# Layer-0 MLP placed in the block of the attention's second half, its buffers laid over the attention's inputs

### Which function is being tuned?

```python
def _wkv_scan(r, k, v, w):                     # layer 0 attention: 16 heads of 8
    def step(state, inp):
        r_t, k_t, v_t, w_t = inp
        state = state * jnp.exp(w_t)[..., None] + k_t[..., None] * v_t[..., None, :]
        o_t = jnp.einsum('bhkv,bhv->bhk', state, r_t)
        return (state, o_t)
...
def fp4_quant_dequant(x):                      # blocks of 16 along the last dim
    scale = jnp.maximum(jnp.max(jnp.abs(xb), axis=-1, keepdims=True) / 6.0, 1e-12)
    idx = jnp.searchsorted(_MID, jnp.abs(xb / scale))
    q = _GRID[idx] * jnp.sign(xn) * scale
...
gate = fp4_linear(x, w_gate)                   # layer 0 MLP, 128 -> 352 -> 128
y = fp4_linear(x, w_up)
return fp4_linear(jax.nn.silu(gate) * y, w_down)
...
h = _layernorm(x) * (1 + ca) + sa
x = x + ga * _L0_attn_ref(h, ...)
h = _layernorm(x) * (1 + cb) + sb
x = x + gb * _L0_ffn_ref(h, ...)
h = _layernorm(x) * (1 + ca) + sa              # layer 1, with its own mod
x = x + ga * _L1_attn_ref(h, ...)
h = _layernorm(x) * (1 + cb) + sb
x = x + gb * _L1_ffn_ref(h, ...)               # top-1 of 32 experts, plus a shared one
```

### What does the change do?

The stage `mlp0` goes. Its work stands in the same block as the attention's second half, now `attention0_out_mlp0`, with no barrier between. Each engine's list is written out for the seam: layer norm and quantisation of MLP blocks 0 and 1 stand among the last scan pairs and the tails of attention blocks 6 and 7, whose last residuals stand in the first two rounds of the MLP's loop. The MLP's buffers lie in columns of the five attention inputs (r, k, v, g and w) that are no longer read by then, so the expert weights can't be loaded there meanwhile: their loads move to `attention1`, one eighth behind each copy of a block of X on the same queue. PSUM banks are dealt out anew (the gathered sum to bank 4, r to banks 5 and 6). ScalarE loads the table for SiLU, the one for logarithm and exponential again for the last block's guess, and the one for SiLU once more.

```diff
-def attention0_out(nc, a, k, bank, inp, X, spare, r_rows):
+def attention0_out_mlp0(nc, a, k, bank, inp, X, spare, r_rows):
...
-        V, R = (k["psum"][:, 0:2, :], k["psum"][:, 2:4, :]), k["psum"][:, 4:6, :]
-        O, XB = bank[6], bank[7]
+        V, R = (k["psum"][:, 0:2, :], k["psum"][:, 2:4, :]), k["psum"][:, 5:7, :]
+        O, XB = bank[4], bank[7]
...
+        READS = nth(NG - NQ)
+        level, half = sb("level", [P, P]), sb("half", [P, TILES])
+        ss, nrstd = sb("ss", [P, 2, TILES]), sb("nrstd", [P, 2, TILES])
+        within = lambda n, o, w: inp[n][:, o:o + w]
+        HF = TILES * FF
+        hid, hidq = within(RR, 0, HF), within(RR, HF, HF)
+        hidT = within(VV, 0, 3 * BLK).rearrange("p (c t) -> p c t", c=3)
+        xhat, h, hq = (within(VV, (3 + i) * BLK, BLK) for i in range(3))
+        hqT, junk = within(GG, 0, BLK), within(GG, BLK, BLK)
+        sg = within(WW, 0, 2 * FF).rearrange("p (t f) -> p t f", t=2)
+        nq, nh = HF // QBLK, BLK // QBLK
+        small = lambda i, n: within(WW, 2 * FF + i, n)
+        quant_h = Quantise({"am": small(0, nh), "sc": small(nh, nh), "inv": small(2 * nh, nh),
+                            "xn": within(GG, 2 * BLK, BLK), "ex": within(GG, 3 * BLK, BLK)}, BLK, hq)
+        quant_hid = Quantise({"am": small(3 * nh, nq), "sc": small(3 * nh + nq, nq), "inv": small(3 * nh + 2 * nq, nq),
+                              "xn": within(KK, 0, HF), "ex": within(KK, HF, HF)}, HF, hidq)
+        f_level, f_half = sem("mlp_level_made"), sem("mlp_half_set")
+        f_xt, f_ss, f_ve, f_rstd, f_xhat, f_xht, f_h, f_ht = (sem(n) for n in (
...
+        XT, XH, H, DOWN = bank[5], bank[6], bank[0], bank[7]
+        G, U, TURN = k["psum"][:, 1:3, 0:FF], k["psum"][:, 3:5, 0:FF], bank[1:4]
...
+                def norm_rstd(j):
+                    pool.wait_ge(f_ss, j + 1)
+                    if j >= 2:
+                        pool.wait_ge(f_xhat, j - 1)
+                    pool.tensor_scalar(ss[:, j % 2, :], ss[:, j % 2, :], 1.0 / D, LN_EPS, ALU.mult, ALU.add).then_inc(f_ve, 1)
+                    pool.wait_ge(f_ve, j + 1)
+                    pool.tensor_tensor(nrstd[:, j % 2, :], ss[:, j % 2, :], half[:], ALU.pow).then_inc(f_rstd, 1)
...
-                for g in range(NG + 4):
+                for g in range(NG - 1):
...
+                norm_rstd(0)
+                read(NG - 2)
+                newton_error(NB - 2)
+                norm_rstd(1)
+                read(NG - 1)
+                newton_step(NB - 2)
+                tail_norm(NB - 2)
+                norm_rstd(2)
+                tail_gate(NB - 2)
+                norm_rstd(3)
+                newton_error(NB - 1)
                 newton_step(NB - 1)
                 tail_norm(NB - 1)
                 tail_gate(NB - 1)
+                for j in range(4, NB):
+                    norm_rstd(j)
             @block.tensor
...
+                def turn_x(j):
+                    if j == 0:
+                        pe.wait_ge(f_level, 1)
+                        pe.wait_ge(s_read, READS)
+                    else:
+                        pe.wait_ge(f_xhat, j)
+                    pe.wait_ge(s_X, j + 1)
+                    for t in range(TILES):
+                        mm = pe.matmul(XT[:, col(t)], X[:, j * BLK + t * P:j * BLK + (t + 1) * P], level[:], start=True, stop=True)
+                    mm.then_inc(f_xt, 1)
...
+                def turn_h(j):
+                    pe.wait_ge(f_h, j + 1)
+                    if j:
+                        pe.wait_ge(f_hdiv, j)
+                    else:
+                        pe.wait_ge(s_st, NG - 1)
...
+                def gate_up(j, p):
+                    if p == 0:
+                        pe.wait_ge(f_hqT, j + 1)
+                        if j >= 2:
+                            pe.wait_ge(f_hidT, (j - 1) * 3)
+                    if j or p:
+                        pe.wait_ge(f_hid, j * 2 + p)
+                    else:
+                        pe.wait_ge(s_st, NG)
...
+                def down(j):
+                    if j:
+                        pe.wait_ge(f_X, j)
+                    else:
+                        pe.wait_ge(s_X, NB)
...
-                tail_out(NB - 1)
+                    if g == NG - 3:
+                        turn_x(0)
+                    if g == NG - 2:
+                        turn_xhat(0)
+                        turn_x(1)
+                turn_h(0)
+                gather(NG - 2)
+                turn_xhat(1)
+                tail_turn(NB - 1)
+                gather(NG - 1)
+                turn_hq(0)
+                turn_h(1)
+                gate_up(0, 0)
+                turn_x(2)
+                gate_up(0, 1)
+                tail_variance(NB - 1)
+                turn_xhat(2)
+                turn_hq(1)
+                turn_h(2)
+                turn_x(3)
+                for j in range(NB + 1):
+                    if j + 1 < NB:
+                        gate_up(j + 1, 0)
+                    if j:
+                        down(j - 1)
+                    else:
+                        tail_out(NB - 2)
+                    if j + 3 < NB:
+                        turn_xhat(j + 3)
+                    if j + 2 < NB:
+                        turn_hq(j + 2)
+                    if j + 1 < NB:
+                        gate_up(j + 1, 1)
+                    if j == 0:
+                        tail_out(NB - 1)
+                    if j + 3 < NB:
+                        turn_h(j + 3)
+                    if j + 4 < NB:
+                        turn_x(j + 4)
+                    if j < NB:
+                        turn_hidden(j)
...
-                if not on_pool(NG - 1):
-                    read(NG - 1)
+                h_divided(0)
+                h_rounded(0)
                 tail_residual(NB - 3)
-                tail_residual(NB - 2)
-                tail_residual(NB - 1)
+                h_divided(1)
+                h_rounded(1)
+                hidden(0, 0)
+                hidden(0, 1)
+                largest(0)
+                h_divided(2)
+                for j in range(NB + 1):
+                    if j < NB:
+                        divided(j)
+                    if j + 2 < NB:
+                        h_rounded(j + 2)
+                    if j == 1:
+                        tail_residual(NB - 1)
+                    if j + 1 < NB:
+                        hidden(j + 1, 0)
+                    if j < NB:
+                        rounded(j)
+                    if j == 0:
+                        tail_residual(NB - 2)
+                    if j + 1 < NB:
+                        hidden(j + 1, 1)
+                    if j:
+                        residual(j - 1)
+                    if j + 1 < NB:
+                        largest(j + 1)
+                    if j + 3 < NB:
+                        h_divided(j + 3)
...
-                for g in range(NG + 4):
+                for g in range(NG - 2):
...
                 squares(0)
                 normalise(0)
+                guess(NB - 2)
                 modulate(0)
                 squares(1)
+                factor(NB - 2)
+                act.preload_act_table(ACT.Silu)
                 magnitude_h(0)
                 normalise(1)
                 modulate(1)
+                keep_x(NB - 1)
                 copy_hq(0)
-                squares(2)
+                keep_sum(NB - 1)
                 magnitude_h(1)
                 silu(0, 0)
+                squares(2)
+                weight(NB - 2)
                 normalise(2)
                 silu(0, 1)
                 modulate(2)
                 copy_hq(1)
+                act.preload_act_table_set("natural_log_exp_and_others")
+                guess(NB - 1)
+                act.preload_act_table(ACT.Silu)
                 squares(3)
                 magnitude_h(2)
                 normalise(3)
+                factor(NB - 1)
                 for j in range(NB + 1):
...
+                    if j == 0:
+                        weight(NB - 1)
...
+def attention1(nc, a, k, bank, X, experts):
...
-                bn.sp_copies(sp)
+                def load_experts(j):
+                    n = E // NB
+                    some = bass.ds(j * n, n)
+                    for name, o in (("gate", 0), ("up", FI)):
+                        sp.dma_start(experts[:, some, o:o + FI], a[f"L1_ffn_routed_{name}_w"][some].rearrange("e p i -> p e i")).then_inc(s_w, 16)
+                    for c in range(2):
+                        sp.dma_start(experts[:, some, 2 * FI + c * D:2 * FI + (c + 1) * D],
+                                      a["L1_ffn_routed_down_w"][some, c * P:(c + 1) * P, :].rearrange("e p n -> p e n")).then_inc(s_w, 16)
+                bn.sp_copies(sp, load_experts)
+                load_experts(NB - 2)
+                load_experts(NB - 1)
+                sp.wait_ge(s_w, NB * 64)
...
-            attention0_out(nc, a, k, bank, inp, X, arena[:, 5 * NTOK:], nc.dram_tensor("r_rows_dram", (P, NTOK), F32).ap())
```

(215 more changed lines are left out.)

308 lines of the change are left out of this document (6 added, 302 removed).

### What does the profiler show before the change?

How to read it: one execution, slowest core, us unless ns; L and a number is a source line. 1 busy time by engine, 2 the same in 40 slices (tenths; PEclk the granted TensorE clock), 3 DMA queues, 4 the chain that set the end, 5 groups by cost and what they waited for, 6 DMA issues and landing times. The chain is left out here.

```text
span 790.0 us, 9475 instructions
## 1 busy us (share of the span) xinstructions
PE 592.3 (75%) x2438; PEld 374.5 (47%) x2438; DVE 579.7 (73%) x1024; ACT 333.3 (42%) x734; POOL 291.3 (37%) x265
## 2 busy tenths in 40 slices
PE   3377758999986357787674899997687993999960
PEld 3222315545542134554343344442574563999960
DVE  7498958999993147999984899994688552555535
ACT  2244561345543344655331555551354221555530
POOL 4144444799986310100000110000233671666650
PEclk9998986999997577999986899998556996999995
DMA  6196015334430397000000000000100112233217
GB/s 159 54 173 96 0 57 182 102 113 134 120 120 27 104 327 208 0 1 2 0 0 27 14 27 14 0 0 0 54 27 1 44 50 69 77 93 99 75 39 212
DMA packets 69934, 57.26 MB, mean 72 GB/s; under 512 B 7328, under 2 KB 59008, under 8 KB 69888
## 3 DMA queue, kind: packets, MB, share of 16 engines
q1 hardware_dynamic: 50480, 43.02, 18.7%
q10 hardware_dynamic: 16336, 7.39, 5.3%
q0 software_dynamic: 3072, 6.31, 2.4%
HBM read 38.83 MB, written 14.73 MB: 68 GB/s over the span
## 5 line engine op out<-in xcount | busy, mean ns | idle before, releaser
L1986 POOL DMA_INDIRECT routed_rows_dram<-s_o,s_token x64 | 61.7, 963 | 47.4 <-issue 28.8
L846 DVE TENSOR_TENSOR_SCAN s_state<-arena,psum 128x1024 f32<-128x1024 f32 x32 | 73.1, 2284 | 0.8
L1899 PE MATMUL psum<-s_xT,s_w 128*128 128x128 f32 x512 | 69.5, 280 | 0.1
L169 POOL TENSOR_TENSOR s_n_rstd<-s_n_ve,s_n_half 128x4 f32<-128x4 f32 x24 | 25.9, 1079 | 115.7 <-DVE s_n_ve L165 115.7
L790 PE MATMUL psum<-s_prod,centre 128*128 128x512 f32 x128 | 64.1, 625 | 3.8 <-POOL s_prod L719 3.8
L1899 PEld LDWEIGHTS psum<-s_xT,s_w 128*128 128x128 f32 x512 | 63.9, 196 | 0.5 <-DVE s_w L1961 0.5
L719 POOL TENSOR_TENSOR s_prod<-s_rs,s_state 128x1024 f32<-128x1024 f32 x24 | 57.0, 2374 | 16.2 <-DVE s_state L846 16.2
L1375 PE MATMUL psum<-s_us,w_bc 128*128 128x512 f32 x128 | 57.7, 596 | 1.7 <-ACT s_th L1495 1.7
L623 PE MATMUL psum<-s_mixed,w 128*128 128x512 f32 x80 | 45.6, 710 | 14.8 <-DVE s_mixed L539 14.8
L768 PE MATMUL psum<-s_upper,pick 128*128 128x512 f32 x80 | 40.7, 509 | 15.1 <-DVE s_state L846 8.6
L1961 DVE COPY s_w<-arena 128x512 f32 x64 | 27.3, 427 | 29.6 <-issue 28.2
(11 more groups left out here) (245 smaller groups left out, 1437.1 us busy)
## 6 DMA issues: line engine op xcount, KB each, us to landing
s_rs<-r_rows_dram SPq DMA_DIRECT2D x48, 256.0 KB, 3.7
s_xt<-sorted_rows_dram SPq DMA_DIRECT2D x8, 516.0 KB, 4.0
arena<-L_ffn_routed_gate_w_dram SPq DMA_DIRECT2D x8, 512.0 KB, 7.3
arena<-n_L_ffn_routed_up_w_dram SPq DMA_DIRECT2D x8, 512.0 KB, 7.0
arena<-L_ffn_routed_down_w_dram SPq DMA_DIRECT2D x16, 256.0 KB, 6.6
s_xs<-X SPq DMA_DIRECT2D x12, 256.0 KB, 2.3
sorted_rows_dram<-empty ACTq DMA_DIRECT2D x1, 2128.5 KB, 31.2
s_x<-in_L_attn_x_dram SPq DMA_DIRECT2D x8, 256.0 KB, 3.0
```

Source lines behind the costliest of these rows:

```text
L846: dve.tensor_tensor_scan(flat(st[:, g % 3]), flat(decay[:, g // NQ % 2]), flat(V[g % 2]), 0.0, ALU.mult, ALU.add).then_inc(s_st, 1)
L1899: mm = pe.matmul(GU[n % 4][:, c * P:(c + 1) * P], w[:, n % 2, c * P:(c + 1) * P], xT[:, n % 2, :], start=True, stop=True)
L1986: pool.indirect_dma_start(routed_rows, bass.IndirectOffsetOnAxis(ap=token[:, g % 2, n % GROUP:n % GROUP + 1], axis=0), o[:, n % RING, :], ...
```

### What were the times without the change?

| what | value |
|---|---|
| median of 3 runs | 792.67 us (789.29 to 795.72) |
| profiled execution | 791.81 us, its span 790.0 us |
| TensorE busy | 592.3 us (75%) |
| VectorE busy | 579.7 us (73%) |
| ScalarE busy | 333.3 us (42%) |
| GpSimd busy | 291.3 us (37%) |

### What was expected?

Latency, not work, was taken to bound the seam, and VectorE the loop. The loop starting 24 us earlier, less 2 us for two residuals, nets 22 us off 792.7, given as 770.5 us, between 760 and 781.

### Faster or slower?

New time over old: 0.9727, so faster.

The changed kernel takes 771.34 us (median of 4 runs, 769.51 to 772.53) against 792.6 us for the kernel before beside it; the ratio is 0.9727, with a 95% interval of 0.9698 to 0.9757. The profiled execution has a span of 770.0 us, 20.0 us less than before.

What follows compares the result with a forecast made beforehand.

Steps and rivals of the forecast that it cites:

- The start of the chain: At the attention-MLP seam: the first centring product, needing only X of block 0, starts beside the scan beginning at 237.39 us.
- The length of the chain: First centring product to first hidden scales: 35.6 us alone, plus 8 us of ScalarE's tails for blocks 6 and 7.
- The cost in the loop: In the MLP's loop: two residuals of the attention's tail now stand in VectorE's list and cost about 2 us.
- the fixed lists hold each other up: Rival at the seam: gathers, tails and first down product wait in turn, about 802 us; slower by over 1% given 0.02.
- The loads: Expert loads moved into layer 1's attention, 12.6 MB at 93 GB/s over 135 us: copies of X in time, 0 us.

### Why was the prediction right in its time, and wrong in two of its terms?

**The main cause.** The attention's scans and the MLP's loop both keep VectorE busy; between the last scan and the loop VectorE had 45.7 us of waits: for the attention's last tails, for a barrier, and for the MLP's first layer norm and quantisation, one behind the other. The change runs the two chains beside each other; the waits fell to 16.6 us and the loop began 29.2 us earlier. With the changed kernel's buffers, banks and loads but each engine's list in the old order the kernel took 790.98 us, ratio 0.998 to the kernel before, against 771.34 us and 0.9727 for the changed one, and VectorE's waits there were back at 43.8 us: the interleaving of the lists is the gain.

**The start of the chain.** The prediction put the first centring product beside the scan at 237.4, one pair ahead of the last. It ran one pair earlier still, at 235.76, beside the scan that began at 234.47, where TensorE's list has it. Right in kind, 1.6 us off.

**The length of the chain.** It was to take 35.6 us as before and 8 us more for the tails of two blocks on ScalarE. It took 40.19 us, from 235.76 to 275.95, so 4.6 us more. Either more of the tails fitted into waits than was counted, or TensorE's higher clock (below) gave some of it back; no run parts the two. These two terms made the loop's start 29.2 us earlier where 24 were forecast.

**The cost in the loop.** This is the term that was mis-sized most. The prediction counted only VectorE's two residuals, 2 us. The loop grew by 9.2 us, from 122.7 to 131.9: the first round by 5.6, the second by 3.5. In the first round VectorE waits for ScalarE, whose list has the logarithm, the exponential and two table loads of 1.28 us of attention block 7 ahead of what VectorE needs: without them the round fell from 21.98 to 18.63 us and the kernel took 768.53 us. GpSimd's products of that tail also lengthened VectorE's passes by 0.95 us twice; with these products cut to one column the passes were back at 0.69 and 1.63 us, but the round was only 0.84 us shorter and the kernel took 770.59 us, as the waits for ScalarE remained. The second round lost its time to one residual standing too late in VectorE's list: moved one step ahead, the two rounds took 38.62 instead of 40.82 us, and the kernel 768.02 us. (768.53 and 768.02 us lie little below the 769.51 to 772.53 us of the changed kernel's runs; the lengths of the rounds are the firmer evidence.) The prediction had named this way of losing ("the fixed lists hold each other up") only as the rival in which everything fails together; it was there in part. The first down product of the loop did wait for the attention's last residual, 1.94 us. And the gather of the last scan pair, which stands in TensorE's list behind a transpose of the MLP, ran only at 257.21 (L849), though GpSimd's product for it was done at 250.83; before, it ran at 248.40 (L790), as soon as its product was there. So the tail of block 7 began 9 us later than before, behind part of the preparation; no run moved this gather, so what it cost is not shown.

**The loads.** They were to cost nothing in layer 1's attention, and did: that stage went from 127.1 to 127.6 us while 12.6 MB came in beside it. With only the loads moved in the kernel before, it took 794.48 us, ratio 1.0006, so they had not held up the MLP's start by anything that the time shows either.

The net of 22 us came out at 20.0 us in the profiled executions, since the earlier start (5 us more than counted) and the dearer loop (7 us more) nearly cancel. That they cancel is luck. The forecast of 770.5 us (792.7 less 22 is 770.7) lies 0.8 us from the 771.34 measured; the length of the chain and the cost in the loop, two of its terms, were not right.

What stays open is how much of the 29 us is TensorE's clock. Between the last scan and the first hidden scales the granted clock was 0.58 and then 0.73 before, and 0.84 after. No run holds the clock and changes only the order. TensorE's busy time between these two points fell from 32.2 to 24.1 us, with 10 products fewer in it; so 8 us is an estimate, from these rows, of the most that the clock gave, had every product stood on the chain.

### What carries over to other kernels?

Where two stages meet, sum the waits of the engine that binds on both sides, from its last pass of the one to its steady state in the other: here 45.7 of 62 us, of which interleaving two dependent chains got 29 back. The Trainium skill, Perfetto Trace Analysis, section Optimization Strategy, says that where the most-contended engine changes over time, interleaving the regimes may help. Here a stretch in which no engine was the limit lay between two in which VectorE was, and the traces agree in kind: interleaving took 20.0 us off the span.

Then price what moves into the bound stage on every engine that feeds the binding one, not on that engine alone. Two residuals of 0.8 us were the visible cost. Most of the rest of the 9.2 us were waits, for a table switch and its logarithm and exponential, and for one residual, each at its place in an in-order list; 1.9 us were VectorE's passes beside GpSimd's. ScalarE's busy sum would not have shown it: 13.3 us in a round whose usual length is 15.4. The place in the list has to be read, pass by pass.

### What did the runs show of the hardware?

A VectorE pass with both operands in SBUF and a GpSimd product with both in SBUF took their turns in these traces rather than share. GpSimd's product ran from 287.84 to 289.71, 1.87 us where it alone takes 1.26, and VectorE's pass, begun at 288.63, took 2.57 where it alone takes 1.62: 0.95 us more, and it ended 1.49 us behind the other, as if it had moved hardly at all until then. The Trainium skill, SBUF — State Buffer, section "SBUF: two separate sides", tells of this as an exclusive lock that the first of the two, a VectorE operation with two SBUF inputs or a GpSimd one that reads SBUF, holds for its whole instruction; the traces agree. The scans, with one operand in PSUM, ran at 2.29 us beside GpSimd's products with the state at 2.35 to 2.38 us; such a product took 2.34 us with VectorE idle (at 246.00 before).

The moved loads filled 111 GB/s of DMA traffic in a stage whose VectorE and TensorE passes did not lengthen: VectorE was busy for 107.29 us in it before and 107.49 after, TensorE for 111.37 and 111.66.

A table load between two passes of ScalarE took 1.28 us and no more: the first one here ran from 274.19 to 275.47, behind a pass that ended at 274.18, and the next pass began at 275.49.

TensorE's granted clock fell to 0.61 in the stretch of the MLP's start when only the loads were moved, and that stretch took 38.0 us; before, it took 35.8 us at 0.73. Eight centring products took 2.07 us there (2.08 before), where TensorE came from a stretch mostly of waits (busy for 11.63 of 26.02 us before), and 1.05 us in the changed kernel, where it comes to them straight from its work for the scans: the two levels of 1.2 and 2.4 GHz.
